# Own keys and queries projected for both tiles at once, a value bias moved into a copy, and a new order of steps

**Trace summary.** The page is one execution under the profiler, slowest core; times in us unless marked ns, Lnnn a source line. Parts: engine busy times, 40 slices in busy tenths (PEclk is TensorE's granted clock), DMA queues, the critical chain, the costliest instruction groups (busy, mean ns, idle before and its releaser), DMA issues.

```text
span 122.8 us, 3651 instructions; the slowest of 8 cores (113.8 to 122.8 us)
## 1 busy us (share of the span) xinstructions
PE 109.1 (89%) x1459; PEld 71.7 (58%) x1459; DVE 76.8 (63%) x185; ACT 68.6 (56%) x119; POOL 39.9 (32%) x118
## 2 busy tenths in 40 slices
PE   6979979999999799988999898997999869998950
PEld 2447667777777473533566587663675536765630
DVE  4005305465336767999999742577989878974362
ACT  3223120004644336379999999625796897899400
POOL 8994400004502315722342230303316314241011
PEclk9999999999999999999999999999999999999995
DMA  4799300002489902586000000000000000000001
GB/s 69 128 272 351 102 0 5 0 0 90 166 166 166 180 13 74 187 180 84 3 5 0 5 0 5 0 0 0 5 0 0 5 3 0 5 0 5 5 0 43
DMA packets 6066, 7.14 MB, mean 58 GB/s; under 512 B 721, under 2 KB 5345, under 8 KB 5986
## 3 DMA queue, kind: packets, MB, share of 16 engines
q1 hardware_dynamic: 5728, 6.84, 23.9%
q10 hardware_dynamic: 290, 0.07, 0.3%
q0 software_dynamic: 32, 0.00, 0.0%
HBM read 5.19 MB, written 1.70 MB: 56 GB/s over the span
## 4 chain that ended last, share of the span: by engine, by line
PE 56%; issue 16%; DVE 8%; ACT 7%; POOL 5%; DMA 4%; SPq 1%; POOLq 1%; DVEq 0%
PE ps L515 9%; PE ps L424 7%; PE ps L466 7%; DVE negmax L809 5%; PE ps L453 5%; PE ps L489 5%; DMA early<-in_early_dram 4%; PE ps L583 3%; PE ps L559 2%; PE ps L577 2%; PE ps L644 2%; PE ps L554 2%; PE ps L560 1%; PE ps L596 1%; PE ps L432 1%
## 5 line engine op out<-in xcount | busy, mean ns | idle before, releaser
L809 DVE TENSOR_REDUCE negmax<-ps 128x2 f32<-128x1024 f32 (+1 forms) x40 | 38.1, 1004 | 2.9 <-PE ps L466 2.6
L715 ACT ACTIVATE probs<-ps 128x1024 f32<-128x1024 f32 x36 | 35.2, 1023 | 6.1 <-PE ps L483 4.9
L424 PE MATMUL ps<-idle 128*128 128x512 bf16 x53 | 19.8, 439 | 1.5 <-DVE idle L756 1.0
L515 PE MATMUL ps<-probs,vp 128*32 128x128 f32 (+1 forms) x640 | 19.8, 265 | 0.3 <-ACT probs L715 0.3
L515 PEld LDWEIGHTS ps<-probs,vp 128*32 128x32 f32 x640 | 15.1, 109 | 2.9 <-issue 0.7
L1024 POOL TENSOR_TENSOR rs<-ms,minushalf 128x1 f32<-128x1 f32 x8 | 4.5, 559 | 26.4 <-DVE ms L885 18.1
L809 DVE TENSOR_REDUCE m_own<-ps 128x4 f32<-128x512 f32 (+1 forms) x7 | 5.1, 764 | 8.0 <-PE ps L453 8.0
L424 PEld LDWEIGHTS ps<-idle 128*128 128x128 bf16 x53 | 5.0, 108 | 8.2 <-issue 3.0
L721 ACT CAST qst<-ps 3x256 bf16<-3x256 f32 x22 | 7.9, 360 | 2.2 <-PE ps L596 1.9
L466 PE MATMUL ps<-kstC,qst 64*128 64x512 bf16 x32 | 6.1, 383 | 2.2 <-DVE negmax L809 0.9
L453 PE MATMUL ps<-k_own,q_own 32*128 32x128 f32 x64 | 7.4, 397 | 0.7 <-issue 0.7
(11 more groups left out here) (146 smaller groups left out, 185.3 us busy)
## 6 DMA issues: line engine op xcount, KB each, us to landing
rows<-in_vectors_dram SPq DMA_DIRECT2D x1, 640.0 KB, 9.7
feed<-in_feed_dram SPq DMA_DIRECT2D x1, 512.0 KB, 8.7
sel<-in_c_sel_dram SPq DMA_DIRECT2D x1, 384.0 KB, 7.5
cross<-in_cross_dram SPq DMA_DIRECT2D x1, 384.0 KB, 10.2
k_parts_B<-ks SPq DMA_DIRECT2D x1, 384.0 KB, 2.9
kstB<-k_parts_B SPq DMA_DIRECT2D x2, 192.0 KB
k_parts_C<-ks SPq DMA_DIRECT2D x1, 384.0 KB, 2.9
kstC<-k_parts_C SPq DMA_DIRECT2D x2, 192.0 KB
```

Of the source, the lines that this page charges most:

```text
L424: nc.tensor.matmul(dst.rearrange("p (a b) -> p a b", b=P), idle[:, :], idle[:, :].rearrange("p (o b) -> p o b", o=1).to_broadcast([P, 4, P ...
L515: mm = nc.tensor.matmul(dst[32 * j:32 * j + 32, at:at + n], vp[i][:, 2 * t + c if s == "A" else c, 4 * quad + j, :], probs[t][:, src:src + ...
L715: ins = nc.scalar.activation(probs[t][:, n * 1024:(n + 1) * 1024].rearrange("p (g n) -> p g n", g=2), src, ACT.Exp, scale=SCALE)
L809: return nc.vector.tensor_reduce(dst, src, AX.X, ALU.max, negate=True)
```

**Starting point.**

| what | value |
|---|---|
| median of 3 runs | 125.27 us (124.9 to 126.59) |
| the profiled execution, its own time | 124.62 us |
| span of its slowest core (core 2) | 122.8 us |
| spans of the eight cores | 113.8 to 122.8 us |
| busy share PE, DVE, ACT, POOL | 89%, 63%, 56%, 32% |
| largest in the chain of waits | PE 56%, issue 16%, DVE 8% |
| idle matmuls (L424) | 53, 19.8 us of PE |

**Computes.**

```python
mask = (j <= i) & (i - j < 64)
bias = slopes[:, None, None] * (j - i)
def _mha(qx, kx, wq, bq, wk, bk, wv, bv, wo, bo, mask, bias):
    q = qx @ wq + bq;  k = kx @ wk + bk;  v = kx @ wv + bv      # split in 16 heads
    s = q k^T / sqrt(8) (+ bias, masked)
    return softmax(s) v @ wo + bo
x = _layernorm(x + mha(x, x, A), g1, be1)                       # stage A
x = _layernorm(x + mha(x, mem, B), g2, be2)                     # stage B
x = _layernorm(x + gelu(x @ w1 + b1) @ w2 + b2, g3, be3)
q_norm, c_norm = rmsnorm(x, g_q), rmsnorm(mem, g_c)             # stage C
x = rmsnorm(x + softmax(q_norm Wq (c_norm Wk)^T / sqrt(8)) (c_norm Wv) @ Wo, g_out)
```

**Modification.**

1. The four KQ steps become one. Two matmuls of 256 columns write the position term (now with the key bias in a second row of `slopes`), and four of 256 columns project both tiles. ScalarE empties one bank, VectorE the other. The weights `early` come in two transfers.
2. The value bias of stages A and B is added when the transposed attention output is copied; the step BO (bias through the output weights, two products) and what it fed go away.
3. `last_weights` and `key_mask` move from VectorE to GpSimd.
4. ORDER is new throughout. At its start 12 idle matmuls stand in place of 9, the context transpose and the value projection come ahead of the first X, and CN (context means on VectorE) comes after the first weighted values. KC, the keys of stage C, moves behind the scores of stage B.

```diff
-XTA1@0+9 kQA1.1@1+1 xTA0@0+1 CN KQA1.0@2+1 KQA0.1@1 KQA0.0@0 xA1.1@23 cTB@4 XA0.1@10 XA0.0@23 vA@4 KB@0 MA0@3
-XA1.0@24 SA0.1@01 SA0.0@56 MA1@4 PA0.2@0 PA0.3 RA0.1 PA0.0@5 PA0.1 rA0.0 SA1.1@01 DA0.0@5 DA0.1@4 SA1.0@23 BO@5
-WA0@4+1 PA1.2@0 PA1.0@5 OA0@4 PA1.3 NA0 PA1.1 RA1.0 rA1.1 CTC@2 DA1.0@4 XTB0@5 DA1.1@0+1 QB0@5+2 WA1@0 OA1@4+1
-QSB0@50 NA1 KC@2 xB0.0@45 xB0.1@67+3 XTB1@0+1 xB0.3@23+1 QB1@0 xB0.2@45+1 VB@6+2 xB0.4@23+2 QSB1@70 xB0.7@45+1
+XTA1@0+12 XTA0@1 KQA@01 cTB@2 vA@0 xA0.0@34 xA0.1@01 KB@2 XA1.0@34 MA0@0 XA1.1@12 SA0.0@34 LW SA0.1@01 MA1@3
+PA0.0@4 PA0.1 rA0.0 PA0.2@0 PA0.3 RA0.1 CN DA0.0@4 SA1.0@23 DA0.1@0 SA1.1@56 wA0@0 OA0@2 PA1.0@0 PA1.1 RA1.0
+PA1.2@5 PA1.3 NA0 DA1.0@2 RA1.1 DA1.1@5 XTB0@0 cTC@6 QB0@0 WA1@5 OA1@2+1 NA1 QSB0@50 xB0.1@56 xB0.0@23+1
+xB0.3@01+1 XTB1@4+1 VB@7 xB0.2@45+2 QB1@2 mB0.0@7+1 xB0.5@01 SB0.1@67 xB0.4@45 QSB1@32 mB0.1@6+1 xB1.2@01+2
...
-        bvb, zero = sb("bvb", [P, 2, P]), sb("zero", [P, P])
-        bo2 = sb("bo2", [P, 2, D])
...
-            sp.dma_start(early[:, :], a["early"]).then_inc(early_loaded, 16)
+            for n in range(2):
+                sp.dma_start(early_parts[n], a[f"early{n}"]).then_inc(early_loaded[n], 16)
...
-                elif name == "KQ":
-                    pe.wait_ge(slopes_loaded, 16)
-                    nc.tensor.matmul(dst[:, 0:P], slopes[:, n * P:(n + 1) * P], slopes[:, (2 + t) * P:(3 + t) * P],
-                                     start=True, stop=False)
-                    pe.wait_ge(early_loaded, 16)
-                    wait_emptied(pe, ("XT", "A", t, 0))
-                    mine = x_pad[:, PAD + t * P:PAD + (t + 1) * P]
-                    nc.tensor.matmul(dst[:, 0:P], w_own[:, n, :], mine, start=False, stop=True)
-                    mm = nc.tensor.matmul(dst[:, P:2 * P], w_own[:, 2 + n, :], mine, start=True, stop=True)
...
+            def own_projections(step):
+
+                both = [empty_banks(step.key + (n,)) for n in range(2)]
+                pe.wait_ge(slopes_loaded, 16)
+                for n in range(2):
+                    nc.tensor.matmul(both[n][:, 0:LQ], slopes[:, n * P:(n + 1) * P], slopes[:, 2 * P:], start=True,
+                                     stop=False)
...
+                wait_emptied(pe, *[("XT", "A", t, 0) for t in range(QT)])
+                for n in range(2):
+                    pe.wait_ge(early_loaded[n], 16)
+                    nc.tensor.matmul(both[n][:, 0:LQ], w_own[n][:, 0, :], x_pad[:, PAD:], start=False, stop=True)
+                    mm = nc.tensor.matmul(both[n][:, LQ:2 * LQ], w_own[n][:, 1, :], x_pad[:, PAD:], start=True,
+                                          stop=True)
+                    mm.then_inc(act_filled if by_act(step, step.key + (n,)) else dve_filled, 1)
...
+                        if name == "W" and s != "C":
+                            act.wait_ge(cols_loaded, 16)
+                            ins = nc.scalar.activation(dst, block_of, ACT.Identity, bias=bv_cols[:, STAGE[s]:STAGE[s] + 1])
...
+            def own_operands(step):
+                act.wait_ge(act_filled, ACT_AT[step.key + (0,)] + 1)
+                act.wait_ge(early_loaded[0], 16)
+                src = banks_of(step.key + (0,))
+                nc.scalar.copy(k_own[:, 0, PAD:], src[:, 0:LQ])
+                for i in range(2):
+                    ins = nc.scalar.activation(own_queries(0, i), windows(src), ACT.Identity,
+                                               bias=q_own_col[:, i:i + 1], scale=q_mask[:, i:i + 1])
+                ins.then_inc(act_emptied, 1)
...
-                        last_weights()
-                        key_mask()
...
+                elif name == "LW":
+                    last_weights()
+                    key_mask()
```

More of the change, by code:

```diff
@@ L64 @@
 ORDER = """
-XTA1@0+9 kQA1.1@1+1 xTA0@0+1 CN KQA1.0@2+1 KQA0.1@1 KQA0.0@0 xA1.1@23 cTB@4 XA0.1@10 XA0.0@23 vA@4 KB@0 MA0@3
-XA1.0@24 SA0.1@01 SA0.0@56 MA1@4 PA0.2@0 PA0.3 RA0.1 PA0.0@5 PA0.1 rA0.0 SA1.1@01 DA0.0@5 DA0.1@4 SA1.0@23 BO@5
-WA0@4+1 PA1.2@0 PA1.0@5 OA0@4 PA1.3 NA0 PA1.1 RA1.0 rA1.1 CTC@2 DA1.0@4 XTB0@5 DA1.1@0+1 QB0@5+2 WA1@0 OA1@4+1
-QSB0@50 NA1 KC@2 xB0.0@45 xB0.1@67+3 XTB1@0+1 xB0.3@23+1 QB1@0 xB0.2@45+1 VB@6+2 xB0.4@23+2 QSB1@70 xB0.7@45+1
-mB0.0@6 mB0.1@1 xB0.5@23 SB0.0@67 SB0.3@45 xB1.3@01 SB0.1@67+1 xB1.1@23 XB0.6@45+1 mB0.2@0 SB0.2@67 XB1.0@23
@@ L70 @@
[L70 to L79, removed]
+xTA1@0+12 XTA0@1 KQA@01 cTB@2 vA@0 xA0.0@34 xA0.1@01 KB@2 XA1.0@34 MA0@0 XA1.1@12 SA0.0@34 LW SA0.1@01 MA1@3
@@ new lines @@
+PA0.0@4 PA0.1 rA0.0 PA0.2@0 PA0.3 RA0.1 CN DA0.0@4 SA1.0@23 DA0.1@0 SA1.1@56 wA0@0 OA0@2 PA1.0@0 PA1.1 RA1.0
+PA1.2@5 PA1.3 NA0 DA1.0@2 RA1.1 DA1.1@5 XTB0@0 cTC@6 QB0@0 WA1@5 OA1@2+1 NA1 QSB0@50 xB0.1@56 xB0.0@23+1
+xB0.3@01+1 XTB1@4+1 VB@7 xB0.2@45+2 QB1@2 mB0.0@7+1 xB0.5@01 SB0.1@67 xB0.4@45 QSB1@32 mB0.1@6+1 xB1.2@01+2
+SB0.0@23 XB0.6@45 SB0.3@67+1 xB1.0@01 mB0.2@2 SB0.2@34+2 xB0.7@67 PB0.0@5 SB0.4@01 XB1.5@34 SB0.5@67 XB1.1@23
+xB1.3@01 mB0.3@4+1 PB0.1 RB0.0 SB0.7@34 XB1.4@62 SB0.6@01 XB1.6@75 mB1.0@6 DB0.0@3 mB1.1@4 PB0.2@2 SB1.0@67
@@ new lines @@
+SB1.1@01 xB1.7@45 MB1.2@3 PB0.3 RB0.1 SB1.2@67 DB0.1@2 SB1.4@01 MB1.3@3+1 SB1.5@67 wB0@2 SB1.3@45 OB0@3 NB0
+SB1.7@12 KC@0 PB1.0@6 tB0@4 PB1.1 rB1.0 UB0.0@0 UB0.1@6 SB1.6@12 FB0@4 GB0 DB1.0@6+1 PB1.2@0 PB1.3 RB1.1 xTC0@1+1
+DB1.1@0 YB0@6 QC0@1 WB1@0 OB1@6 NB1 QSC0@10 XC0.1@61 TB1@2 xC0.0@45 xC0.2@67 UB1.0@2 xC0.3@01 UB1.1@3 FB1@4 VC@6+1
+GB1 xC0.5@01+3 XC0.4@74 XTC1@6+1 YB1@6 MC0.0@3+3 QC1@7 SC0.0@34 mC0.1@7 xC0.7@01+1 QSC1@26+1 xC0.6@34 MC0.2@5+1
+SC0.1@01 XC1.1@72+1 SC0.2@34 SC0.3@56 xC1.0@01 PC0.0@7 mC0.3@3 XC1.7@24 SC0.4@56 SC0.5@01 xC1.3@23 PC0.1 RC0.0
@@ L80 @@
+XC1.2@56 mC1.0@4 SC0.7@23 SC0.6@01 XC1.5@75 PC0.2@4 xC1.4@23 SC1.0@67 MC1.1@5 SC1.1@01 PC0.3 rC0.1 xC1.6@56
+SC1.3@23 SC1.2@01 MC1.2@4 PC1.0@7 SC1.5@34 SC1.4@56 MC1.3@0 PC1.1 SC1.6@34 SC1.7@01 rC1.0 DC1.0@7 DC0.0@5
+DC0.1@6+1 PC1.2@2 PC1.3 RC1.1 WC0@6 DC1.1@2 OC0@6+2 WC1@2 OC1@2 NC0 NC1
 """
@@ L94, in __init__ @@
         head = head.rstrip("01")
-        self.name, self.stage = (head, None) if head in ("BO", "CN") else (head[:-1], head[-1])
+        self.name, self.stage = (head, None) if head in ("LW", "CN") else (head[:-1], head[-1])
         self.key = (self.name, self.stage, self.tile, self.index)
@@ L101 @@
 BY_ACT = ("S", "U")
-BY_DVE = ("D", "O", "F", "BO")
+BY_DVE = ("D", "O", "F")
 def splits(step):
@@ L113, in parts_of @@
         return [(step.key + (g,), step.banks[g:g + 1]) for g in range(2)]
-    if step.name == "QS":
+    if step.name in ("QS", "KQ"):
         return [(step.key + (half,), step.banks[half:half + 1]) for half in range(2)]
@@ L128, in by_act @@
     if step.name == "KQ":
-        return (step.index == 0) != step.other
+        return key[-1] == 0
     return splits(step) or step.name == "K"
@@ L223, in one_batch @@
         minushalf, spare = sb("minushalf", [P, 8]), sb("spare", [P, 8])
-        ident, early, marks = sb("ident", [P, P]), sb("early", [P, 4 * P + 8]), sb("marks", [P, 4 * P], BF16)
+        ident, early, marks = sb("ident", [P, P]), sb("early", [P, 4 * P + 6]), sb("marks", [P, 4 * P], BF16)
         early_v, cols = sb("early_v", [P, P]), sb("cols", [P, 11])
-        slopes = sb("slopes", [1, 2 * P + LQ])
+        slopes = sb("slopes", [2, 2 * P + LQ])
         cross, feed = sb("cross", [P, 9 * P]), sb("feed", [P, 2 * FF])
-        w_own = early[:, 0:4 * P].rearrange("p (i n) -> p i n", n=P)
-        q_mask, q_own_col, k_own_col = early[:, 4 * P:4 * P + 2], early[:, 4 * P + 2:4 * P + 6], \
-            early[:, 4 * P + 6:4 * P + 8]
+        early_parts = early[:, 0:2 * P + 6], early[:, 2 * P + 6:]
+        w_own = [part[:, 0:2 * P].rearrange("p (i n) -> p i n", n=P) for part in early_parts]
+        q_mask, q_own_col = early[:, 2 * P:2 * P + 2], early[:, 2 * P + 2:2 * P + 6]
         identb, twice, band, first_band = (marks[:, i * P:(i + 1) * P] for i in range(4))
@@ L256, in one_batch @@
         x_loaded, ident_loaded = sems("x_loaded", QT), sem("ident_loaded")
-        early_loaded, early_v_loaded, cols_loaded = sem("early_loaded"), sem("early_v_loaded"), sem("cols_loaded")
+        early_loaded, early_v_loaded, cols_loaded = sems("early_loaded", 2), sem("early_v_loaded"), sem("cols_loaded")
         cross_b_loaded = sem("cross_b_loaded")
@@ L266, in one_batch @@
         mask_stacked = sem("mask_stacked")
-        half_set, zero_set, pad_set, mparts_set = sem("half_set"), sem("zero_set"), sem("pad_set"), sem("mparts_set")
+        half_set, pad_set, mparts_set = sem("half_set"), sem("pad_set"), sem("mparts_set")
         k_pad_set, idle_set = sem("k_pad_set"), sem("idle_set")
         values_zeroed, values_set = sem("values_zeroed"), sem("values_set")
-        mask_made, bias_cols, bias_made = sem("mask_made"), sem("bias_cols"), sem("bias_made")
+        mask_made = sem("mask_made")
         context_steps, context_power, context_normed = (sem("context_steps"), sem("context_power"),
@@ L323, in copied_blocks, with own_queries @@
```

(89 more changed lines are left out.)

**After the run.** Change in run time: -5.3%.

The changed kernel takes 120.38 us in the median of four runs (119.08 to 127.91; two further ones took 117.92 and 118.86 us), against 125.21 us; the ratio is 0.947 with a 95% interval of 0.938 to 0.956, or about 118.5 us where the kernel before takes 125.2. The profiled execution took 121.47 us, with a span of 119.6 us on its slowest core. In some executions a few cores run at a lower granted clock and end late (in that of 127.91 us one core, at 126.0 us with 0.874); the ratios leave those executions out, the medians of the runs do not, and what follows compares single cores.

The account below looks back on a forecast made before the run. TensorE was taken to bound stage A on slow cores: 2.9 + 3.2 = 6.1 us gained, less up to 0.9, plus 0.5 for BO, from 125.3 to 119.3 us; with some cores keeping the higher clock 118.9 us, range 113.5 to 125.

Parts of the forecast that it names:

- the slow cores differ from the fast one by the clock in stage A: Stage A: core 2 runs at TensorE's 1.2 GHz, core 6 at 2.4 GHz; an X step takes 2.08 against 1.16 us.
- the likeliest case for cores that stay at the lower level: Stage A on a slow core at the lower clock: about 6 us should go.
- an earlier first X: Stage A, slow core: first X at about 13.4 us against 16.25 us, a gain of 2.9 us.
- the context transpose and the value projection moved ahead: Ahead of the first X of stage A: 1.1 + 2.1 us of later work already done, a gain of 3.2 us.
- up to 0.9 us: Stage A: one X step moved ahead of the rise of the clock gives this back (2.08 less 1.16).
- a dropped step: BO, the bias through the output weights: dropping it brings perhaps 0.5 us.
- some cores might keep the higher clock: Some cores may keep the higher clock throughout, so 118.9 us was said in place of 119.3 us.
- its slow core: Core 2 of the kernel before, ending at 122.8 us, with its first X at 16.25 us.
- the landing of the context at 10.2 us: Ahead of the first X: context lands at 10.2 us, then 1.1 + 2.1 us of work, first X at about 13.4 us.
- Its rival: Stage A: TensorE idles some 2 us, clock falls, some eight pieces cost 0.9 us more each, 126.5 us; slower by over 2%: 0.11.
- The new order of stages B and C: Stages B and C: the new order put at zero, give or take 2 us.

Follow-up runs that it names:

- the first four experiments: Kernel before: three more idle matmuls 122.42 us, waits filled 117.1 us; changed kernel: context transpose and value projection behind X median 126.7 us, stage C keys early ratio 0.934.

**Why the prediction was right, and where its terms were wrong.**

The forecast was 118.9 us and faster; the ratio of 0.947 puts the kernel at about 118.5 us. The total was met by terms that were off in both directions, so that it came so near is luck.

The main cause of the measured outcome is TensorE's clock in stage A. Before, seven of eight cores ran their first X steps (the products that give the row maxima) and the projections behind them at 1.2 GHz (sixteen small products of an X step in 2.08 us, granted clock 0.50 on six of the seven), and only one kept 2.4 GHz (1.16 us); that one ended at 113.8 us, the others at 118.7 to 122.8 us. After, all eight were at 2.4 GHz there. The proof is a kernel that moves no work: the kernel before with ten more idle matmuls in front of two waits ran at 2.4 GHz on all eight cores and took 117.1 us, a ratio of 0.937 (0.929 to 0.945). The reverse holds as well: in the changed kernel with the context transpose and the value projection put back behind X steps, so that TensorE stands for 1.19 us ahead of the first X, seven of eight cores fell to the lower level before stage B in the profiled execution, which took 121.39 us. Twelve idle matmuls at the start in place of nine are a part of the cause: alone, in the kernel before, they brought 124.62 us down to 122.42 us, and in the profiled execution of that kernel no core was still at the lower level when it made keys and queries.

Point by point:

- The prediction saw that the slow cores differ from the fast one by the clock in stage A. That held, and so did the direction.
- It priced the likeliest case for cores that stay at the lower level: 6.1 us from an earlier first X and from the context transpose and the value projection moved ahead, less up to 0.9 us, plus 0.5 us for a dropped step. (Taken in full these give 119.6 us, not the 119.3 us it names.) This is the step that failed. No core stayed low, and the first S (scores) came 8.2 us earlier on the median core (27.1 to 18.9 us). That some cores might keep the higher clock was worth 0.4 us in the forecast; it was the whole matter. The part that work moved or merged brings by then is 2 to 3 us: with the clock held, the first S comes at 22.0 us in the kernel before with filled waits, at 21.0 us on the one fast core of the kernel before, and at 18.9 us in the new one.
- It took its slow core from the slowest, whose first X starts at 16.25 us. That core was low from its first matmul on: the pairs of 128-column products for keys and queries take 0.80 us on it and 0.49 us on the fast one, so the late X is itself mostly the clock's doing. On the six other slow cores the first X starts between 11.7 and 15.1 us; their loss lies in the X steps, and on two of them partly in keys and queries too.
- It put the landing of the context at 10.2 us, from VectorE's first use of it, and so had TensorE idle for 2 us. The row does show the landing, as VectorE's wait of 0.50 us ends with that transfer, but for one core of the kernel before. The transfer took 5.2 to 7.7 us from its issue over the eight cores before and 4.7 to 7.2 us after (7.1 and 4.7 us on core 2). After, seven cores waited less than 0.8 us for it, and one 1.49 us; on core 2 the transposes start at 8.54 us.
- Its rival, that this idling makes the clock fall, did not come in the profiled execution of the changed kernel. It came in two others: in variants of that kernel one core waited 1.97 us and another 2.31 us for the context, and the value projection behind the wait took 1.91 and 1.92 us in place of 1.16 us. Its price was too high: the clock was back within or ahead of the first X, not lost for eight steps of 0.9 us.
- It gave half a microsecond to dropping the step that put a bias through the output weights. From the first S to the first output projection it is 7.8 us in place of 9.4 us, for all that lies between; how much of it is that step's was not measured apart.
- The new order of stages B and C was put at zero. It costs: the keys of stage C, made behind the scores of stage B, come 1.7 to 3.8 us too late on every core, and the clock falls around that wait on every core. Making them early again takes the median core from 113.8 to 111.5 us.
- It reasoned with one slow and one fast core, though the time is the maximum of eight. The median core gained 6.9 us, the slowest 3.2 us in the profiled executions, since with the clock even, rare waits decide: 4.81 us inside the weighted values on one core, 3.44 us on another.

This last wait is one for instructions, as far as traces can show it. Wherever it occurs it stands ahead of the last of the same 64 products, and the trace has a transfer of 16 KB on an instruction queue there (twelve in the span; I take them for TensorE's, the engine with by far the most instructions). The profiled executions of the changed kernel, of the one with the keys of stage C made early and of the one with a large load held back have sixteen such waits, of 0.33 to 4.81 us, and each ends 1.3 to 1.8 us after that transfer has ended. On the two late cores of the changed kernel it runs only at 29.6 and 30.1 us, on the six others at 25.5 to 27.2 us; on core 2 it took 1.5 us and ended 1.6 us before TensorE goes on. Why it starts late is open. It comes while 768 KB of weights and constants are being loaded. With those loads held back by 10 to 14 us no such wait passed 1.41 us, but the kernel did not get faster (119.97 us), and one trace is not enough to exclude chance. The Trainium skill (Runtime: NRT & Kernel Launch, section on instruction fetch mechanics) has each engine's sequencer fetch its next 16 KB block through a DMA queue of its own, mostly hidden behind the current one. The traces agree that such transfers are there; in the waits of up to 4.81 us they were not hidden.

What makes the clock fall is only partly shown. Every core whose X steps ran slow had a wait of 0.6 us or more ahead of X or of the projections (one, core 2 of the kernel before, was low even ahead of its waits), but such a wait doesn't suffice: the fast core of the kernel before waited 1.19 us for its early weights and 0.88 us ahead of X and stayed high, and of three cores that waited 1.97, 2.31 and 3.66 us for the context in variants of the changed kernel the first two fell and the third did not. With X behind a wait of 1.19 us the clock fell, on four cores by the next X step and on three about 10 us later, behind a second wait of 0.70 us. The Trainium skill (TensorE: Matmul & The Clock Gate, Part 1) says that the array is at 1.2 GHz by default and that activity releases it to 2.4 GHz. The traces agree: on core 2 of the kernel before the early idle matmuls take 0.43 us for 512 columns, later ones 0.22 us. The same section puts the cost of the ramp under 1% of a typical kernel's span. That is the rise at the start, and most of what is lost here is a fall behind it: being at the higher level in stage A, with ten idle matmuls, was worth 5.9 us of 120.7 us on the median core, or 5%.

**What to carry to other kernels.**

Compare a known product's duration across all cores before pricing any change to the order of work: if it comes in two sizes, find which wait stands ahead of the change from one to the other, and try idle matmuls in that wait first, since they cost two characters of the plan. When the time is the maximum over cores that run the same program, price the forecast for the core that will be slowest afterwards, and expect that evening out one stage hands the maximum to some rare wait in another. A producer may be moved later only as far as its transfers' whole chain stays ahead of the consumer: here the key's store and reload were moved until the consumer waited for them.

**What the runs showed of the hardware that was not expected.**

- Ten idle matmuls of zeros made a kernel of 124.6 us run in 117.1 us.
- Core 2 of the kernel before stayed at the lower level from its first matmul at 0.98 us until behind the value projection at 24.4 us (2.08 us), though TensorE was busy for 5.23 of the 6 us from 6 to 12 us.
- TensorE was busy 4.90 and 5.00 of 5.00 us in two stretches at the lower level (core 0 of the kernel before, 15 to 25 us at 0.50), and the clock did not rise until the value and key projections had run. With the higher level kept up to the same X steps, by idle matmuls in the waits, it did not fall during them.
- The granted clock printed for core 2 before was 1.00 from 10 to 25 us while its products took 2.08 us, as on the cores with 0.50.
- Of seven executions of the kernel before on the chip of the first four experiments, three had a core that ended by 113.1 us, a different core each time: which cores are fast changes from one execution to the next.
- TensorE stood still for up to 4.81 us ahead of one and the same product, and went on 1.3 to 1.8 us after a 16 KB instruction transfer had ended, in all sixteen such waits of three kernels.
